# Order of SBUF allocations in a three-phase linear-attention and feed-forward kernel: small tiles placed ahead of large ones

## The diff under test

The same tiles, in the same sizes, are allocated in another order. In the first phase Sh, Sl, ident, minus1, onesd and carry now stand ahead of Vh and all that follows it, and in the second sdc stands ahead of scb, stats to rstd ahead of xs, and suc ahead of identb. In the third phase sg, su2 and neghalf stand ahead of wdh. No instruction, size or wait is edited.

```diff
--- before.py
+++ after.py
@@ -136,6 +136,11 @@
         xh, xl = sb("xh", [P, DC, MT], F32R), sb("xl", [P, DC, MT], F32R)
         xst = sb("xst", [P, XS, MT])
         cosb, sinb = sb("cosb", [P, MT]), sb("sinb", [P, MT])
+        Sh, Sl = [sb(f"Sh{i}", [P, HD], F32R) for i in range(2)], [sb(f"Sl{i}", [P, HD], F32R) for i in range(2)]
+        ident = sb("ident", [P, P])
+        minus1 = sb("minus1", [P, 1])
+        onesd = sb("onesd", [P, P // G])
+        carry = sb("carry", [P, KV])
         pj = [ctx.enter_context(nc.psum_tensor(f"pj{i}", [P, MT], F32)) for i in range(NB)]
         psc = [ctx.enter_context(nc.psum_tensor(f"psc{i}", [P, G * CH], F32)) for i in range(2)]
         pnum = [ctx.enter_context(nc.psum_tensor(f"pnum{i}", [P, G * CH], F32)) for i in range(2)]
@@ -177,11 +182,6 @@
         zc = sb("zc", [P, MT])
         dn = sb("dn", [P, MT])
 
-        Sh, Sl = [sb(f"Sh{i}", [P, HD], F32R) for i in range(2)], [sb(f"Sl{i}", [P, HD], F32R) for i in range(2)]
-        ident = sb("ident", [P, P])
-        minus1 = sb("minus1", [P, 1])
-        onesd = sb("onesd", [P, P // G])
-        carry = sb("carry", [P, KV])
 
         first = {}
         for kind, g, c, d in [e for e in EVENTS["PE"] if e[3]] + [e for e in EVENTS["PE"] if not e[3]]:
@@ -569,7 +569,7 @@
         fa, fb = sb("fa", [P, FB, QC]), sb("fb", [P, FB, QC])
         fh, fl = sb("fh", [P, FB, QC], F32R), sb("fl", [P, FB, QC], F32R)
         fo = sb("fo", [P, FB, QC])
-        scb = sb("scb", [P, D])
+        sdc, scb = sb("sdc", [P, FB]), sb("scb", [P, D])
         da = sb("da", [P, T * H // P])
         nt = [sb(f"nt{i}", [P, H, CH]) for i in range(2)]
         rb = [sb(f"rb{i}", [P, H * CH]) for i in range(2)]
@@ -577,13 +577,13 @@
         oh = [sb(f"oh{i}", [P, H, CH], F32R) for i in range(2)]
         ol = [sb(f"ol{i}", [P, H, CH], F32R) for i in range(2)]
         x1 = [sb(f"x1{i}", [P, D]) for i in range(2)]
+        stats, mv, ve, rstd = sb("stats", [P, 6]), sb("mv", [P, 2]), sb("ve", [P, 1]), sb("rstd", [P, 1])
         xs, xb, xc = sb("xs", [P, DC, MT]), sb("xb", [P, DC, MT]), sb("xc", [P, DC, MT])
         xsh, xsl = sb("xsh", [P, DC, MT], F32R), sb("xsl", [P, DC, MT], F32R)
         x2 = sb("x2", [P, DC, MT])
+        suc = sb("suc", [P, DC])
         identb, had, hadr = sb("identb", [P, P]), sb("had", [P, P]), sb("hadr", [P, P], F32R)
         neghalf = sb("neghalf", [P, 1])
-        stats, mv, ve, rstd = sb("stats", [P, 6]), sb("mv", [P, 2]), sb("ve", [P, 1]), sb("rstd", [P, 1])
-        suc, sdc = sb("suc", [P, DC]), sb("sdc", [P, FB])
         py = [ctx.enter_context(nc.psum_tensor(f"py{i}", [P, D], F32)) for i in range(2)]
         pt = [ctx.enter_context(nc.psum_tensor(f"pt{i}", [P, DC, CH], F32)) for i in range(2)]
         ph = [ctx.enter_context(nc.psum_tensor(f"ph{i}", [P, MT], F32)) for i in range(DC)]
@@ -995,6 +995,8 @@
         stage = sb("stage_c", [P, NS, DC * P])
         x2st = sb("x2st", [P, DC, MT])
         x2h, x2l = sb("x2h", [P, DC, MT], F32R), sb("x2l", [P, DC, MT], F32R)
+        sg, su2 = sb("sg", [P, FB]), sb("su2", [P, FB])
+        neghalf = sb("neghalfc", [P, 1])
         pgu = [ctx.enter_context(nc.psum_tensor(f"pgu{i}", [P, MT], F32)) for i in range(4)]
         pyc = [ctx.enter_context(nc.psum_tensor(f"pyc{i}", [P, D], F32)) for i in range(NCH)]
         x1_v = x1_d.rearrange("(n p) d -> n p d", p=CH)
@@ -1024,8 +1026,6 @@
         th = [sb(f"th{i}", [P, MT]) for i in range(2)]
         hh, hl = [sb(f"hh{i}", [P, MT], F32R) for i in range(2)], [sb(f"hl{i}", [P, MT], F32R) for i in range(2)]
         x1r = [sb(f"x1r{i}", [P, D]) for i in range(NCH)]
-        sg, su2 = sb("sg", [P, FB]), sb("su2", [P, FB])
-        neghalf = sb("neghalfc", [P, 1])
         stats, mv, ve, rstd = sb("statsc", [P, 6]), sb("mvc", [P, 2]), sb("vec", [P, 1]), sb("rstdc", [P, 1])
 
         block = ctx.enter_context(nc.Block())
```

## What the kernel has to compute

```python
q, k, v = heads(x @ Wq.T), heads(x @ Wk.T), heads(x @ Wv.T)      # 16, 4, 4 heads of 128
q, k = rope(q), rope(k)
qf, kf = elu(q) + 1.0, elu(k) + 1.0
def step(carry, inp):                                            # over the 4096 tokens
    state, z = carry
    q_s, k_s, v_s = inp
    state = state + k_s[..., :, None] * v_s[..., None, :]
    z = z + k_s
    num = jnp.einsum('bhe,bhed->bhd', q_s, state)
    den = jnp.einsum('bhe,bhe->bh', q_s, z)[..., None] + EPS
    return ((state, z), num / den)
x = layernorm(x + out @ Wo.T)
h = fwht(x * SU_ug) / SCALE
up, gate = h @ W_up.T * (Wscale_ug[:INTER] * SCALE), h @ W_gate.T * (Wscale_ug[INTER:] * SCALE)
h = fwht(silu(gate) * up * SU_dp) / SCALE
x = layernorm(x + h @ W_down.T * (Wscale_dp * SCALE))
```

## The kernel as it stood

| what | value |
|---|---|
| measured time, median of 3 runs | 2474.19 us (2472.37 to 2474.48) |
| profiled execution: its own time, and the span of its trace | 2474.19 us, 2472.5 us |
| PE (matmul) busy | 2345.7 us, 95% of the span |
| PEld (weight load) busy | 1901.5 us, 77% |
| DVE busy | 1496.3 us, 61% |
| ACT busy | 1058.9 us, 43% |
| POOL busy | 837.4 us, 34% |
| DMA | 198.72 MB, mean 80 GB/s |

### One profiled run, no edit

The page is one execution under the profiler, slowest core; times in us unless marked ns, Lnnn a source line. Parts: engine busy times, 40 slices in busy tenths (PEclk is TensorE's granted clock), DMA queues, the critical chain, the costliest instruction groups (busy, mean ns, idle before and its releaser), DMA issues. The chain is left out here.

```text
span 2472.5 us, 32932 instructions
## 1 busy us (share of the span) xinstructions
PE 2345.7 (95%) x10593; PEld 1901.5 (77%) x10593; DVE 1496.3 (61%) x2102; ACT 1058.9 (43%) x1937; POOL 837.4 (34%) x731
## 2 busy tenths in 40 slices
PE   6999999999999993999999599999999999999997
PEld 5777778777877772777777488888888888888886
DVE  6878686777778675777788344435343434343434
ACT  5666676766666662244333433222222222222221
POOL 4667676767767662533554000000000000000000
PEclk9999999999999997999999699999999999999999
DMA  4021010101011117677775333101010101000000
GB/s 145 32 65 63 35 68 34 68 34 68 34 64 55 43 52 262 221 255 252 261 235 177 128 103 102 36 1 51 0 51 0 51 0 41 10 30 21 25 25 17
DMA packets 104123, 198.72 MB, mean 80 GB/s; under 512 B 41488, under 2 KB 42384, under 8 KB 93840
## 3 DMA queue, kind: packets, MB, share of 16 engines
q1 hardware_dynamic: 104080, 198.17, 23.3%
HBM read 134.70 MB, written 63.44 MB: 80 GB/s over the span
## 5 line engine op out<-in xcount | busy, mean ns | idle before, releaser
L1215 POOL TENSOR_TENSOR rstdc<-vec,neghalfc 128x1 f32<-128x1 f32 x32 | 17.5, 548 | 1051.5 <-DVE vec L1155 1051.5
L1167 DVE SCALAR_TENSOR_TENSOR th<-th,pgu 128x512 f32<-128x512 f32 x128 | 88.0, 688 | 403.8 <-ACT th L1110 403.7
L1110 ACT ACTIVATE th<-pgu,sg 128x512 f32<-128x512 f32 x128 | 88.0, 687 | 470.3 <-PE pgu L1048 470.3
L472 POOL TENSOR_TENSOR tb<-tb,sinb 128x512 f32<-128x512 f32 x160 | 218.9, 1368 | 98.6 <-ACT tb L338 97.8
L678 PE MATMUL py<-woh,oh 128*128 128x512 f32 x512 | 204.6, 400 | 31.3 <-DVE ol L820 31.3
L1048 PE MATMUL pgu<-x2h,wgh 128*128 128x512 f32 x512 | 200.5, 392 | 15.6 <-DVE x2l L1197 15.6
L255 PE MATMUL pj<-xh,wqh 128*128 128x512 f32 x512 | 204.4, 399 | 4.2 <-DVE Kf L416 1.8
L1123 ACT ACTIVATE hh<-th 128x512 fp32r<-128x512 f32 x128 | 80.8, 632 | 296.6 <-DVE th L1176 296.6
L678 PE MATMUL py<-woh,ol 128*128 128x512 f32 x512 | 201.3, 393 | 0.0
L678 PE MATMUL py<-wol,oh 128*128 128x512 f32 x512 | 201.1, 393 | 0.0
L255 PE MATMUL pj<-xl,wqh 128*128 128x512 f32 x512 | 200.9, 392 | 0.0
(11 more groups left out here) (163 smaller groups left out, 5711.8 us busy)
## 6 DMA issues: line engine op xcount, KB each, us to landing
num_scratch<-no SPq DMA_DIRECT2D x128, 256.0 KB, 2.4
nt<-num_scratch SPq DMA_DIRECT2D x32, 1024.0 KB, 5.3
rb<-rden_scratch SPq DMA_DIRECT2D x32, 1024.0 KB, 6.3
x2st<-x_scratch SPq DMA_DIRECT2D x36, 256.0 KB, 3.6
xst<-in_xT SPq DMA_DIRECT2D x34, 256.0 KB, 4.0
xr<-in_x SPq DMA_DIRECT2D x32, 256.0 KB, 5.5
x_scratch<-x SPq DMA_DIRECT2D x32, 256.0 KB, 4.8
x_scratch<-x SPq DMA_DIRECT2D x8, 1024.0 KB, 5.6
```

What stands on the lines that cost most here:

```text
L472: nc.gpsimd.tensor_tensor(tb[c][:, :], tb[c][:, :], sinb[:, :], ALU.mult).then_inc(sin_done, 1)
L1110: nc.scalar.activation(th[s][:, :], pgu[2 * s][:, :], ACT.Tanh, scale=sg[:, f:f + 1]).then_inc(tanh_done, 1)
L1167: nc.vector.scalar_tensor_tensor(out=th[s][:, :], in0=th[s][:, :], scalar=1.0, in1=pgu[2 * s][:, :], op0=ALU.add, op1=ALU.mult).then_inc(g ...
L1215: nc.gpsimd.tensor_tensor(rstd[:, :], ve[:, :], neghalf[:, :], ALU.pow).then_inc(rc_done, 1)
```

## Measured

New time over old: 1.0068, so slower.

| | before | after |
|---|---|---|
| median | 2474.3 us (2472.37 to 2475.09) | 2489.84 us (2488.59 to 2492.25) |
| span of the profiled execution | 2472.5 us | 2491.6 us |
| granted clock, mean | 0.98 | 0.98 |

The ratio is 1.0068, with a 95% interval of 1.0058 to 1.0079: slower by 0.68%, 15.5 us. Both programs have the same instructions in the same order on every engine.

What follows compares the result with a forecast made beforehand. The prediction took TensorE to bound the kernel, idle only in the second phase. With nothing removed and nothing added its terms summed to 0 us, so it forecast 2475 us, range 2466 to 2515.

Steps and rivals of the forecast that it cites:

- likeliest case: Whole kernel: no change, 2475 us, with a chance of 0.55 of staying within 0.2%.
- That the change edits no instruction, and that TensorE bounds the kernel: All phases: only SBUF start addresses change; TensorE busy 793.08 of 800.00 us in the attention phase, 800.00 in the third.
- That address plays no part, so the sum is 0: Whole kernel: if start addresses do not matter, nothing is removed and nothing added, 0 us.
- matmul groups of 389 to 400 ns: TensorE's 512-column matmuls: 389 to 400 ns whether reading weights and x or tiles that now shift.
- That the second phase has idle time to give or to take: Second phase: TensorE busy 270.49 of 300.00 us; only its some 30 us idle per 300 could give a gain.
- The rival by which it would be slower: Mostly attention phase: GpSimd dearer off round addresses, 712 of 800 us; 30 to 40 us added, about 2510; slower 0.34.
- the 1696: GpSimd's subtraction: 1696 ns reading Kf against 1332 reading tb, same shape, taken as a hint of address differences.
- VectorE's product pr: VectorE: pr takes 1078 ns against 692 for hl, put down to GpSimd's company and not to address.
- The range: Whole kernel: 2466 to 2515 us, with chances of 0.11 faster, 0.55 within 0.2% and 0.34 slower.

## Review

### Why the prediction was wrong in its likeliest case

**Main cause.** The kernel became slower by 15.5 us because the small tiles put the starts of the operands of TensorE at different remainders modulo 256 bytes, and its stream of matmuls then runs below its settled pace. What counts is the start of the stationary operand (loaded into the engine for the next matmul) against that of the moving operand (streamed through it in the running one). Before, all large tiles began at the same remainder and in the third phase the 512-column matmuls followed each other every 226.7 ns; between 1600 and 2400 us 3531 of them were done before the change and 3489 after, at the same granted clock of 1.00. Keeping the new order and adding unused pads so that the remainders agree again gave 2470.94 us, the time of before (ratio 0.9997, 0.9987 to 1.0006). Most of the loss lies in the third phase: its part of the change alone cost 12.4 us (2484.68 against 2472.28 us).

**That the change edits no instruction, and that TensorE bounds the kernel: right.** Every engine's program and all waits were unchanged. It was read as safety, but it means the opposite: in the third phase, with 800.00 of 800.00 us busy, a few ns more per matmul go into the time in full.

**That address plays no part, so the sum is 0: this step failed.** The prediction held for likeliest that nothing is added, and took matmul groups of 389 to 400 ns as a sign that tiles which stay and tiles which shift are alike; what came was 15.5 us. The groups were alike because all their tiles began at one remainder; a row of the kernel before can't show what a difference would do, as it had none. Nor was there a row in which both operands stay: of the three, one reads a tile that stays and one that shifts, and two read only tiles that shift. Three runs show what counts. With all tiles of every phase moved by 160 bytes together the kernel took 2472.29 us, where that of before took 2472.2 beside it. With only the stationary operands of the third phase's down projection (hh and hl) moved by 160 bytes it took 2487.98, and with only the moving ones (wdh and wdl) 2485.15. So no operand is slow by its own start; the difference between the two is what costs.

**How the third phase loses time though down's operands moved together.** It repeats blocks of 12 gate, 12 up and 12 down matmuls. In the changed kernel the stationary and the moving operands of down both begin at 288 modulo 512, those of gate and up at 128. The difference exists only where down follows up and gate follows down, but TensorE needs about ten matmuls to come back to 226.7 ns: the first nine of gate take 2.09 us, 232 ns each, the last three 0.68 us. Each such crossing costs about 0.05 us; two in each of 128 blocks make 12.8 us, where 12.4 were measured. The difference itself acts already on the last matmul ahead of a crossing: the last of up goes from 226.6 to 236.6 ns, as hh is loaded in its time.

**That the second phase has idle time to give or to take: right in substance.** Its projections with Wo lost about 6 ns each, as their stationary operands oh and ol began 64 bytes off the moving woh and wol: 233.3 ns on average from start to start instead of 227.4. Over all of them that is 8.5 us, but the phase grew by 2.8 us in the one trace. TensorE's waits at its transposes absorbed part of it; the waits of TensorE between 960 and 1405 us (us in total, times, longest), first before and then after:

```profile
PE pt L645 <- DVE x L788: 23.5, 22, 4.8
```

```profile
PE pt L645 <- DVE x L788: 18.3, 16, 6.0
```

With a distance of 128 bytes there instead, at about the same pace (232.4 ns), the phase was only 0.5 us longer.

**The first phase.** It grew by 4.2 us in the one trace, where kernels with the same first phase scatter from 928.3 to 930.4 us. Its products of Qh with Sh and Sl, which did not move while Qh did, went from 391 to 395 and 397 ns; the product of Ah and Vl, which moved together, stayed at 392. The pace fell over the whole phase: among its matmuls that start 200 to 300 ns after the one before, some 3290, the mean spacing is 230.8 ns after the change and 229.3 to 229.4 in the kernel before and in all six others, whose first phases have one remainder. That is some 5 us, of which part went into waits. With the third phase's 12.4 us taken off, the 15.5 us between the medians leave 3.1 us for the first two phases together, less than the 7.0 us of the two profiled executions; no run set the two phases apart.

**The rival by which it would be slower: the right side by the wrong engine.** It held that GpSimd would slow down, from 1332 towards 1696 ns an operation, and give 2510 us. Its subtraction reading tb went from 1332 to 1338 ns and the one reading Kf from 1696 to 1686, so the shift moved neither; and tb and Kf begin at the same remainder as each other in both kernels, so the 1696 was no mark of a remainder. VectorE's product pr stayed at 1075 to 1078 ns. In these groups only TensorE's matmuls follow the addresses.

**The range** held the time since it was opened towards slower for an effect of addresses, but that side of it was sized from GpSimd's operations, which did not change. That 2489.84 us lies inside is luck as far as the mechanism goes; the likeliest case was 15 us too low, and the cost on TensorE had no term.

**Alignment against difference.** All starts 32 bytes past a multiple of 64 cost nothing, while unequal remainders cost about 3% of the pace (226.7 to 233 ns). The Trainium skill, SBUF — State Buffer, section Operand start alignment, asks that an operand start at a multiple of its element size, and adds that this is about legality, not speed. Every start here is such a multiple, so no run here tests that rule.

The Trainium skill, SBUF — State Buffer, section A bandwidth-pool intuition that's wrong (but worth ruling out), gives TensorE a second, independent read port for its weight loads. By independence alone the distance between the two operands should not matter; it did here, by 15.9 us of the third phase with only the stationary ones moved, and the measurement decides.

### What to carry to other kernels

Where TensorE is full with matmuls like these (512 columns in fp32r, each with its own weight load; no other kind was tried), look at where its operands begin: keep all tiles that it reads, stationary and moving, at one remainder modulo 256 bytes within a partition, by allocating tiles of odd small sizes behind the large ones or by padding them. An edit that leaves every instruction as it is can still change the pace of the bounding engine; count matmuls per stretch, since busy time shows 800.00 of 800.00 us either way.

### What the runs showed of the hardware

- Matmuls of 512 columns in fp32r, each with its own weight load, settle at 226.7 ns from start to start at granted clock 1.00. With the operands 160 bytes apart it is about 233 ns with the stationary ones moved and 234 with the moving ones moved. Distances of 64 and 128 bytes also cost (second phase, from 227.4 ns on average to 233.3 and 232.4), 0 and 256 do not.
- It is the stationary operand of the next matmul against the moving operand of the running one: the last up matmul takes 236.6 ns to the next start when only hh behind it has moved, 226.6 when only wdh has.
- After a crossing between groups of operands with other remainders, about ten matmuls pass before the pace is settled again, at a cost of about 0.05 us. Back from down, the gate matmuls lost 14 ns where only down's moving operands were off, and 38 where only its stationary ones were.
- All large tiles at a start that is no multiple of 64 bytes (32 past one) cost this kernel nothing: 2472.29 us against 2472.2 of before on the same chip.
- Why a difference of the starts costs time inside the chip, and why settling takes about ten matmuls, no run shows.
